# Second norm under gate/up in another ring order, two tiles a step; fourth raw block behind the out stage on an earlier signal; xn sums in three out tiles

## The diff under test

`z_tile` gives a pair with odd p the three S tiles of the ring first and the E tiles last. The z loads of the odd pair leave the end of the out stage and stand in the gate/up stage, four in step 0, behind the `save` of the sums, then two and two a step; the subtractions and the multiplies follow two and two. In GpSimd's list the first two subtractions of a step move behind the first product and the raw load. The fourth raw block (`raw` part 1) of the unit after an even out unit waits for pos 3 of the last out tile instead of pos 6. The four `moving_w` of xn at the out tiles of an even pair stand in tiles 0, 1 and 2 instead of one in each of four.

```diff
@@ units
+            tail = 3 if st == "O" and i % 2 == 0 else 6
@@ z_tile
-        return (E[:, 4], E[:, 5], E[:, 6], S[:, 6], S[:, 9], S[:, 7])[z_at[p, z][0]]
+        if p % 2:
+            return (S[:, 6], S[:, 9], S[:, 7], E[:, 4], E[:, 5], E[:, 6])[z_at[p, z][0]]
+        return (E[:, 4], E[:, 5], E[:, 6])[z_at[p, z][0]]
@@ VectorE
-        Z_STEPS = {1: ((), (0, 1)), 2: ((2, 3, 4), (5, 6)), 3: ((7, 8, 9), (10, 11)),
-                   4: ((12, 13), (14, 15))}
+        Z_STEPS = {1: ((), (0, 1)), 2: ((2, 3), (4, 5)), 3: ((6, 7), (8, 9)),
+                   4: ((10, 11), (12, 13)), 5: ((14, 15), ())}
@@ VectorE, stage_o
                 if p % 2 == 0:
                     v.wait_ge(v_xs, 16 * (p + 2))
-                    moving_w(XN, i, v_xn)
+                    for k in ((0,), (1, 2), (3,), ())[i]:
+                        moving_w(XN, k, v_xn)
@@ GpSimd, raw, part 1
-                    g_.wait_ge(p_pos[6], units[u - 2]["last"] + 1)
+                    g_.wait_ge(p_pos[units[u - 2]["tail"]], units[u - 2]["last"] + 1)
@@ GpSimd
-        SUBS = {1: ((0, 1, 2), (3, 4)), 2: ((5, 6, 7), (8, 9)), 3: ((10, 11, 12), (13, 14)),
-                4: ((15,), ())}
+        SUBS = {0: ((), (0, 1)), 1: ((2, 3), (4, 5)), 2: ((6, 7), (8, 9)), 3: ((10, 11), (12, 13)),
+                4: ((14, 15), ())}
@@ GpSimd, stage_fgu
                     raw(u0 + q + 1, 1)
-                for z in first:
-                    ln2_sub(p + 1, z)
                 g_.wait_ge(v_f11, 2 * g + 2)
                 g_.wait_ge(a_f11, g + 1)
                 tt(HF[p % 2][:, q, 0], S[:, 1], S[:, 0], ALU.mult).then_inc(g_f11, 1)
                 if p == ps[-1]:
                     raw(u0 + q + 2, 0)
+                for z in first:
+                    ln2_sub(p + 1, z)
@@ SyncE, load_z
             if z >= ring:
                 q_.wait_ge(v_zn, 16 * p + z - ring + 1)
-            elif k >= 3:
-                scratch(q_, ph_of["O", p, 0], (6, 9, 7)[k - 3])
-            elif k >= 1:
-                q_.wait_ge(p_st2, 4 * (p + 1))
-            elif p % 2 == 0:
-                q_.wait_ge(g_w, 16 * (p + 1))
-            else:
-                q_.wait_ge(v_zn, 16 * p)
+            elif p % 2 == 0:
+                if k >= 1:
+                    q_.wait_ge(p_st2, 4 * (p + 1))
+                else:
+                    q_.wait_ge(g_w, 16 * (p + 1))
+            elif k < 3:
+                scratch(q_, ph_of["O", p, 0], (6, 9, 7)[k])
+            elif k == 3:
+                q_.wait_ge(v_zn, 16 * p)
+            else:
+                q_.wait_ge(p_st2, 4 * (p + 1))
@@ SyncE, end of stage_o
-            if p % 2:
-                for z in (3, 4, 5, 0, 1, 2):
-                    load_z(p, z)
             save(u0 + 8, False)
@@ SyncE, stage_fgu
-        Z_LOADS = {2: ((6, 7), (8, 9, 10)), 3: ((11, 12), (13, 14, 15))}
+        Z_LOADS = {0: ((0, 1, 2, 3), ()), 1: ((4, 5), (6, 7)), 2: ((8, 9), (10, 11)),
+                   3: ((12, 13), (14, 15))}
...
                 if p == ps[0]:
                     save(u, True)
-                    save(u + 1, False)
                 for z in first:
                     load_z(p + 1, z)
+                if p == ps[0]:
+                    save(u + 1, False)
                 if p == ps[-1]:
                     load(u + 2, 0)
                 for z in second:
                     load_z(p + 1, z)
```

More of the change, by code:

```diff
@@ L215, in build_nc @@
             head = 4 if st == "O" and i % 2 else 1
-            units.append(dict(st=st, idx=idx, last=last, ends=ends, head=head, asm=asm,
+            tail = 3 if st == "O" and i % 2 == 0 else 6
+            units.append(dict(st=st, idx=idx, last=last, ends=ends, head=head, tail=tail, asm=asm,
                               n_asm=n_asm, n_ld=n_ld[len(units) % 2], saves=0, sums=0))
```

## The computation

```python
xn = _layernorm(x)                               # first norm
r = xn
xn = r * rsqrt(mean(r * r) + EPS_RMS) * norm_w
u = (xn @ in_w.T + in_b) * sigmoid(xn @ gate_w.T + gate_b)
b, c, d = u @ b_w.T + b_b, u @ c_w.T + c_b, u @ d_w.T + d_b
h[t] = a * h[t-1] + b[t]
x1 = x + r + (c * h + d) @ out_w.T + out_b
z = _layernorm(x1)                               # second norm
y = x1 + (silu(z @ wg.T) * (z @ wu.T)) @ wd.T    # wg, wu, wd: int32 times 1/127
```

## The kernel as it stood

| | us |
|---|---|
| median of 3 runs | 3004.19 |
| lowest, highest | 2952.53, 3111.41 |
| the profiled execution | 2944.97 |
| its span, slowest core (1) | 2943.4 |
| spans of all cores | 2913.3 to 2943.4 |
| TensorE matmul busy | 2657.3 (90%) |
| VectorE busy | 1656.2 (56%) |
| ScalarE, GpSimd busy | 907.3 (31%), 912.9 (31%) |
| mean granted TensorE clock of that core | 0.960 of full speed |

### Profiler output for the unedited kernel

How to read it: one execution, slowest core, us unless ns; L and a number is a source line. 1 busy time by engine, 2 the same in 40 slices (tenths; PEclk the granted TensorE clock), 3 DMA queues, 4 the chain that set the end, 5 groups by cost and what they waited for, 6 DMA issues and landing times.

```text
span 2943.4 us, 41683 instructions; the slowest of 8 cores (2913.3 to 2943.4 us)
## 1 busy us (share of the span) xinstructions
PE 2657.3 (90%) x11984; PEld 1173.0 (40%) x11984; DVE 1656.2 (56%) x2398; ACT 907.3 (31%) x1487; POOL 912.9 (31%) x783
## 2 busy tenths in 40 slices
PE   5859978899999985997897899999999999899998
PEld 2324433344444432433333344444444444343443
DVE  0467776745567448653883356674556745742542
ACT  2225312115311123531441243311531114331441
POOL 3004343512211115243654232351221123433333
PEclk9979989999999997998998899999999999999999
DMA  9969999884455757679658845677445576458227
GB/s 160 208 206 230 234 225 225 233 250 153 157 176 173 224 153 189 207 198 249 178 154 221 248 155 189 214 213 231 147 158 177 176 232 198 154 168 261 76 92 238
DMA packets 208556, 569.03 MB, mean 193 GB/s; under 512 B 19920, under 2 KB 64976, under 8 KB 187344
## 3 DMA queue, kind: packets, MB, share of 16 engines
q1 hardware_dynamic: 177504, 509.74, 54.8%
q0 software_dynamic: 30832, 56.63, 13.1%
HBM read 461.96 MB, written 160.96 MB: 212 GB/s over the span
## 4 chain that ended last, share of the span: by engine, by line
PE 63%; DMA 14%; DVE 10%; issue 6%; SPq 2%; POOL 2%; ACT 2%; DVEq 0%; POOLq 0%; ACTq 0%
PE pb L302 62%; DMA c_x<-s 3%; DMA c_w<-e 3%; DMA y<-s 2%; DVE ring L668 2%; DVE e L668 2%; DMA s<-c_x 2%; DMA f_d<-dw_d 2%; DVE s L668 1%; POOL s L1412 1%; SPq L1785 1%; DVE hfa L668 1%; DMA s<-x 1%; PE pb L340 1%; DVE xn2b L668 1%
## 5 line engine op out<-in xcount | busy, mean ns | idle before, releaser
L302 PE MATMUL pb<-u,ring 128*128 128x512 bf16 x4480 | 1007.5, 383 | 47.2 <-DVE ring L668 29.2
L302 PEld LDWEIGHTS pb<-u,ring 128*128 128x128 bf16 x4480 | 440.1, 99 | 592.0 <-issue 80.5
L668 DVE TENSOR_TENSOR s<-pb,s 128x512 f32<-128x512 f32 x608 | 413.8, 689 | 449.0 <-PE pb L302 391.0
L302 PE MATMUL pb<-xn,ring 128*128 128x512 bf16 x1792 | 402.9, 388 | 31.9 <-DVE xn L668 29.3
L302 PE MATMUL pb<-xn2a,ring 128*128 128x512 bf16 x1344 | 315.4, 395 | 66.8 <-DVE ring L668 31.8
L1111 ACT ACTIVATE s<-pb 128x512 f32<-128x512 f32 x320 | 188.8, 596 | 538.0 <-PE pb L302 512.6
L1412 POOL TENSOR_TENSOR s<-s 128x512 f32<-128x512 f32 x144 | 182.1, 1270 | 486.7 <-ACT s L1113 242.6
L302 PE MATMUL pb<-xn2b,ring 128*128 128x512 bf16 x1344 | 297.0, 380 | 15.8 <-DVE s L668 7.5
L1412 POOL TENSOR_TENSOR ch<-s 128x512 bf16<-128x512 f32 x96 | 131.8, 1374 | 486.6 <-DVE s L668 401.1
L302 PEld LDWEIGHTS pb<-xn,ring 128*128 128x128 bf16 x1792 | 177.9, 100 | 255.3 <-issue 67.8
L1113 ACT ACTIVATE s<-pb,s_bias 128x512 f32<-128x512 f32 x192 | 131.9, 687 | 439.9 <-PE pb L302 430.7
(11 more groups left out here) (129 smaller groups left out, 2256.5 us busy)
## 6 DMA issues: line engine op xcount, KB each, us to landing
ring<-cw_bc SPq DMA_DIRECT2D x48, 1024.0 KB, 5.8
ring<-cw_bc SPq DMA_DIRECT2D x48, 768.0 KB, 5.3
s<-c_x SPq DMA_DIRECT2D x142, 256.0 KB, 5.9
ring<-cw_o SPq DMA_DIRECT2D x32, 1024.0 KB, 6.4
c_x<-s SPq DMA_DIRECT2D x128, 256.0 KB, 7.2
ring<-cw_o SPq DMA_DIRECT2D x32, 768.0 KB, 6.9
ring<-cw_a SPq DMA_DIRECT2D x24, 1024.0 KB, 5.5
ring<-cw_fgu SPq DMA_DIRECT2D x24, 1024.0 KB, 5.4
```

The costliest lines, as they stand in the source:

```text
L302: return t.matmul(out, lhsT, rhs, start=start, stop=stop, skip_group_check=True)
L668: return v.tensor_tensor(out, a, b, op)
```

## Forecast, written ahead of the run

Bound, where the change acts, by who feeds TensorE, later VectorE. Terms of 5, 15, 8, 7 and 9 us make 44, from the profiled 2945 to 2901; given as 2912 because timed runs lie higher, range 2880 to 2970.

## Timing with the edit

Faster: a run takes 1.5% less time than it did.

The change made the kernel 1.5% faster: the ratio to the kernel before is 0.9851 (95% interval 0.9806 to 0.9895), or 44 us off about 2945 (31 to 57). The two shortest executions took 2903.4 and 2910.7 us; the shortest of before in the same comparison took 2942.2. The medians of all executions (3058.8 after, 2976.2 before) include some in which one die ran at a lower granted clock, which the ratio leaves out; this is so for the profiled execution after too (3052.3 us), so all rows of it here are from core 1, on the undisturbed die (span 2885.5 us, clock 0.970), the same core number as in the rows of before.

A forecast was written before the change was run, and what follows sets the result against it.

The forecast's parts named there:

- The start of the first FGU(a): Start of the first gate/up stage: fourth raw block in some 10 us sooner, against 5.7 us of TensorE idle; 5 us.
- Stores held in SyncE's list: First gate/up stage: the second window's 10 idle us and as much behind it, some 15 us after new collisions.
- VectorE's even spread: First gate/up stage: two z tiles move into step 5, VectorE's total unchanged and near its limit; only 8 us.
- The second FGU(a): Gate/up stage of the second pass, units only loaded: window with 5.6 idle us and clock 0.86; 7 us.
- The xn sums: Two waits ahead of A(b), 9.7 us, both off the path after the change; 9 us.
- The way to no gain: Gate/up stage: z loads between stores wait, holding stores and raw loads every step; only xn sums remain, about 2950 us.

## Afterwards

### Why the prediction was right in the size and the main cause, and wrong in two terms

The forecast was 44 us off, to 2912 us, in a range of 2880 to 2970; measured were 44 us by the ratio (31 to 57), and the two shortest executions took 2903 and 2911 us. That the two figures agree to the microsecond is luck: in the first FGU(a) 28 us were forecast and 22.9 came, in the out stages and A(b) 9 were forecast and 12.6 came, in the second FGU(a) 7 and 5.3, and these misses cancel.

The main cause of the outcome is the one it named: z loads written ahead of the gate/up stage held SyncE's list for 18.9 us at tiles that come free only in step 1, and with them the weight stores that the next raw loads wait for. With SyncE's part of the change alone (the ring order and the places of the z loads, nothing on the other engines) the first FGU(a) fell from 130.5 to 111.7 us, 18.8 of the 22.9 that the whole change took off, and the kernel took 0.9948 of its time before. With only the first six z loads put back ahead of the stores the stage went from 107.6 back to 120.1.

Point by point:

- The start of the first FGU(a), where a raw weight block comes sooner: 5 us said. With the block back on its later signal the stage took 112.6 instead of 107.6 us. Right in size, though the cores of one execution differ by as much. The block's load left 7.7 us sooner, where some 10 were said, and TensorE's idle time behind it fell from 5.7 to 1.4 us.
- Stores held in SyncE's list, 15 us said: 18.8 for all of SyncE's part. In mechanism half: with only the three held stores moved ahead of the z loads the stage fell by 10.5 us; the trace puts the rest on z tiles that landed late, because GpSimd's raw loads stand behind its subtractions. Nor did the longest idle stretch behind the held stores come from missing weights. The forecast took TensorE's idle half of 1090 to 1110 us together with its waits for weight sums of up to 13.0 us. That longest wait ended 42 us later, and of the idle time 11.33 us ended with ScalarE: two of GpSimd's products stood behind the raw load that waited for the store, ScalarE waited 15.50 us for them, and TensorE for ScalarE. A held entry cost time through work behind it that needed nothing from it.
- VectorE's even spread brings 8 us in the first FGU(a): this step failed. With subtractions and multiplies put back the stage took 107.9 us against 107.6. VectorE busy 19 of 20 us was read as a limit that spreading eases. My reading, which no run isolates: the stage holds the same 98 to 100 us of VectorE's busy time either way, and once the queue is free it is full nearly throughout (99.8 of 108 us), so moving two tiles into the last step only moves the work. The room that the stage had before (98 of 130 us) was the held queue's, and went with it.
- The second FGU(a), 7 us said, reasoned from idle time and clock in a window: 5.3 measured. Only 1.2 of it came with SyncE's part alone. Putting back just VectorE's multiplies cost 4.1 us (90.8 against 86.7). There VectorE has room (72 of 87 us busy after); that a step with five tiles then makes a wait that an even spread takes away is a reading too. The term for the spread stood at the wrong stage.
- The xn sums, 9 us said from two waits of about 4.9: 12.6 measured (O(a) 5.0 twice, A(b) 1.6 and 1.0). The waits were gone as forecast. Not in the sum was what a wait costs behind it: in the first half the first 32 matmuls of A(b) took 8.75 us behind the wait (granted clock 0.80) and 7.22 without it (1.00).

The way to no gain that was named, z loads that stand between the stores and hold both every step, did not come: after, each store of the sums left 0.1 us behind the end of the summing, and on the core shown GpSimd waited for a store twice in the stage, 0.55 and 2.68 us.

One stretch of the kernel before, in step 3 of the first FGU(a), shows VectorE slowed by GpSimd. VectorE's timeline, GpSimd's, and the end of TensorE's longest wait:

```profile
1143.80 0.68 DVE L668 TENSOR_TENSOR ring<-stg,ring 128x1024 bf16<-128x1024 bf16 x1
1144.40 7.80 DVE L668 TENSOR_TENSOR ring<-ring,stg 128x1024 bf16<-128x1024 bf16 x1
```

```profile
1144.88 2.50 POOL L1412 TENSOR_TENSOR hfa<-s 128x512 bf16<-128x512 f32 x2
1147.33 1.26 POOL L1412 TENSOR_TENSOR e<-e 128x512 f32<-128x512 f32 x1
1148.55 1.26 POOL L1412 TENSOR_TENSOR s<-s,e 128x512 f32<-128x512 f32 x1
...
1150.37 1.27 POOL L1412 TENSOR_TENSOR s<-s,e 128x512 f32<-128x512 f32 x1
```

```profile
1153.05 14.50 PE L302 MATMUL pb<-xn2a,ring 128*128 128x512 bf16 x56 [13.01 <-DVE ring L668]
```

A weight sum that takes 0.68 us by itself took 7.80 and ended 0.6 us behind the last of five GpSimd operations, and TensorE's longest wait for such a sum, 13.0 us, ended just behind it. The Trainium skill ("SBUF — State Buffer", Who interferes with whom) says that a VectorE instruction with both inputs in SBUF contends with a GpSimd instruction that reads SBUF; the trace agrees, and VectorE's sums with one input in PSUM keep their 0.68 us throughout. But doing two subtractions at a time, which breaks such rows up, gave nothing measurable in this stage.

### What to carry to other kernels

A load written early into an in-order list costs what stands behind it if its tile is not yet free: look in the timeline of the issuing engine for one row that lasts ten microseconds or more, and for whose buffers the issues behind it release. Then follow the wait on to every engine whose list has an entry behind one of those: here two products behind a raw load were what TensorE lacked. In the two stages here an engine that was busy 19 of 20 us in one window gained from an even spread only where the stage had room once its other waits were gone (72 of 87 us busy, not 99.8 of 108). The lengths before do not tell this (73 of 92 and 98 of 130): divide the busy time by the length that the stage is to have after the change. And compare stages, over all cores: in the second FGU(a) they told 4 us apart, 0.14% of the kernel, where the interval of the timed executions was 0.4 to 0.5% on either side.

### What the runs showed of the hardware

Slowing of VectorE by GpSimd is not bounded by one instruction: one VectorE instruction of 0.68 us was stretched to 7.80 us through five GpSimd operations in succession. And a gap of TensorE can cost more than its length: behind a gap of 3.9 us, 16 matmuls took 5.27 us, and behind one of 1.4 us the same 16 took 3.61.
